# Barriers replaced by single waits, and routing transposes gathered at the end, in a linear-attention and expert kernel

**Profiler page.** One profiled execution on the slowest core, in us unless ns is written; L12 is line 12 of the kernel. 1 busy time (PEld: TensorE's weight loads), 2 busy tenths in 40 slices (PEclk: granted clock), 3 DMA queues, 4 the chain that ended last, 5 costly groups with the idle time before them and its releaser, 6 DMA issues.

```text
span 10143.8 us, 108852 instructions; the slowest of 8 cores (10109.4 to 10143.8 us)
## 1 busy us (share of the span) xinstructions
PE 7078.0 (70%) x31653; PEld 2986.2 (29%) x31653; DVE 2684.1 (26%) x5526; ACT 2141.9 (21%) x3592; POOL 3153.2 (31%) x2673
## 2 busy tenths in 40 slices
PE   2333333788888736888888358888885488888863
PEld 1111111333333312333333123333332233333321
DVE  2333333122222153222221432222213422222225
ACT  0000000222222201222222012222221022222220
POOL 0000000344444402444444014444441044444420
PEclk7666666999999958999999579999997699999975
DMA  2000000444434402444444113333332133333320
GB/s 51 23 19 17 23 19 17 78 64 64 64 63 64 66 25 49 63 64 64 64 64 65 44 36 63 63 63 63 64 64 52 34 63 63 63 63 63 63 42 25
DMA packets 466838, 527.78 MB, mean 52 GB/s; under 512 B 11479, under 2 KB 388314, under 8 KB 466266
## 3 DMA queue, kind: packets, MB, share of 16 engines
q0 software_dynamic: 358848, 436.23, 27.2%
q1 hardware_dynamic: 107418, 84.59, 2.7%
HBM read 923.18 MB, written 33.82 MB: 94 GB/s over the span
## 4 chain that ended last, share of the span: by engine, by line
PE 54%; DVE 15%; POOL 14%; issue 7%; ACT 5%; DMA 4%; DVEq 1%; ACTq 0%; POOLq 0%; SPq 0%
PE bank L242 53%; POOL mixed L551 13%; ACT scr_f L543 3%; DVE scr_bf L591 2%; DVE scr_bf L523 2%; DMA scr_f<-x_fm 1%; DMA scr_bf<-q_scr 1%; DVE scr_bf L527 1%; DVEq L37 1%; DVE scr_bf L596 1%; DVE scr_bf L594 1%; DMA xn_scr<-scr_bf 1%; DVE scr_bf L588 1%; DVE scr_bf L632 1%; DVE scr_bf L351 0%
## 5 line engine op out<-in xcount | busy, mean ns | idle before, releaser
L242 PE MATMUL bank<-xq_bf,wbuf 128*128 128x512 bf16 x17408 | 3813.9, 380 | 15.8 <-DMA wbuf<-dw_all 15.8
L551 POOL TENSOR_TENSOR mixed<-scr_f,mixed 128x512 f32<-128x512 f32 x2112 | 2670.8, 1265 | 3658.0 <-ACT scr_f L543 3389.3
L242 PE MATMUL bank<-scr_bf,wbuf 128*128 128x512 bf16 (+1 forms) x9728 | 2305.5, 374 | 994.3 <-DVE scr_bf L527 415.3
L242 PEld LDWEIGHTS bank<-xq_bf,wbuf 128*128 128x128 bf16 x17408 | 1695.2, 98 | 2104.2 <-issue 92.4
L543 ACT ACTIVATE scr_f<-bank 128x512 f32<-128x512 f32 x2176 | 1299.9, 597 | 2387.2 <-POOL mixed L551 1268.5
L523 DVE TENSOR_TENSOR scr_bf<-bank,scr_bf 128x512 bf16<-128x512 f32 x1024 | 707.7, 691 | 3707.2 <-PE bank L242 3683.1
L242 PEld LDWEIGHTS bank<-scr_bf,wbuf 128*128 128x128 bf16 x9728 | 835.9, 98 | 2470.8 <-issue 1856.9
L514 ACT ACTIVATE scr_bf<-bank 128x512 bf16<-128x512 f32 x1088 | 649.8, 597 | 2493.7 <-PE bank L242 2414.1
L527 DVE TENSOR_TENSOR scr_bf<-scr_bf 128x512 bf16<-128x512 bf16 x1024 | 435.3, 425 | 109.5 <-DVE scr_bf L523 4.2
L496 DVE CAST scr_bf<-bank 128x512 bf16<-128x512 f32 x128 | 88.5, 692 | 1328.1 <-PE bank L242 1328.1
L606 POOL CAST scr_bf<-scr_f 128x2048 bf16<-128x2048 f32 x16 | 30.3, 1892 | 1294.4 <-DVE scr_f L603 1294.4
(11 more groups left out here) (129 smaller groups left out, 2464.3 us busy)
## 6 DMA issues: line engine op xcount, KB each, us to landing
wbuf<-gw_all POOLq DMA_DIRECT2D x136, 1024.0 KB, 10.9
wbuf<-uw_all POOLq DMA_DIRECT2D x136, 1024.0 KB, 15.3
wbuf<-dw_all POOLq DMA_DIRECT2D x136, 1024.0 KB, 19.5
scr_f<-x_fm SPq DMA_DIRECT2D x32, 1024.0 KB, 7.6
out_fm<-scr_f SPq DMA_DIRECT2D x16, 1024.0 KB, 5.2
xn_scr<-scr_bf SPq DMA_DIRECT2D x16, 512.0 KB, 3.0
q_scr<-scr_bf SPq DMA_DIRECT2D x16, 512.0 KB, 2.9
xq_bf<-xn_scr SPq DMA_DIRECT2D x4, 2048.0 KB, 9.9
```

What stands on the lines that cost most here:

```text
L242: return lambda e_, o=bk_ap, l=lhsT, r=rhs, st=first, sp=last: e_.matmul(o, l, r, start=st, stop=sp, skip_group_check=True)
L551: ph = P(lambda e_, hc=hc, tt=tt: e_.tensor_tensor(mixed[:, hc, tt * 512:(tt + 1) * 512], evB[hc % 2], mixed[:, hc, tt * 512:(tt + 1) * 51 ...
```

**Old kernel.**

| what | value |
|---|---|
| median of 3 executions | 10694.73 us (10132.87 to 10704.05) |
| the profiled execution's own time | 10145.31 us |
| its span, slowest core | 10143.8 us |
| mean granted TensorE clock, core 7 | 0.872 |
| TensorE busy | 7078.0 us (70%) |
| VectorE, ScalarE, GpSimd busy | 2684.1, 2141.9, 3153.2 us |
| projection tiles, 100 to 1250 us: TensorE and VectorE busy, clock | 388.80 and 395.59 of 1150 us, 0.65 |
| expert stage and part of an output stage, 3600 to 5500 us: TensorE busy, clock | 1500.61 of 1900 us, 0.93 |

**Computes.**

```python
xn = _layernorm(x)                                   # x: [8, 4096, 1024]
Q = sigmoid(xn @ W_Q); K = sigmoid(xn @ W_K); V = xn @ W_V      # 16 heads of 64
KV = einsum('bnhk,bnhv->bhkv', K, V); k_sum = K.sum(axis=1)
num = einsum('bnhk,bhkv->bnhv', Q, KV)
den = einsum('bnhk,bhk->bnh', Q, k_sum)[..., None] + 1e-08
s = _layernorm((num / den).reshape(B, N, 1024) @ W_fc + xn) * gamma + beta
# router: sigmoid scores of 32 experts in 4 groups, best 2 groups, best 4 experts,
# weights normed to sum 2.5; every expert: down(silu(gate(xn)) * up(xn)), inner size 512
g = silu(sum_over_experts(weight * expert(xn)) + shared_expert(xn))
x = x + s * g
```

**Modification.** It does four things. The barrier at the end of each projection tile and the waits of the x load on all engines are replaced by waits on the operations that last used each buffer. K and V alternate between PSUM banks 5 and 4, instead of both halves using bank 5. The routing weights are cast into a buffer `w_all` that holds all 32 halves, and the 32 transposes and stores follow after the last tile. In the output stage the q loads are issued two tiles ahead and only the last of the four tiles ends in a barrier.

```diff
     for t in range(NT):
         par = t % 2
-        w_extra = []
-        if t >= 2:
-            sn = bar_hist[t - 2]
-            w_extra = [(s_pe, sn[0]), (s_v, sn[1]), (s_s, sn[2]), (s_p, sn[3])]
         ldx = DL(lambda e_, t=t, par=par: e_.dma_start(
             out=xA[par][:],
             in_=x_h[:, t * 256:(t + 1) * 256].rearrange("(c p) t -> p c t", p=128)),
-            d_x[par], *w_extra)
+            d_x[par], (s_p, A_xa[par][0]), (s_v, A_xa[par][1]))
...
         pv = P(lambda e_, par=par: e_.tensor_copy(xbA[:], xA[par][:]),
-               (d_x[par], ldx), (d_st, d_st.n))
+               (d_x[par], ldx), (d_st, d_st.n), (s_v, A_v2), (s_pe, A_g2))
...
             for fh in range(2):
-                bank_reset(5)
-                gk = M([mm(bank[5][:], 5, tok(xnbA, ic), wkv[:, ic, fh * 512:(fh + 1) * 512],
-                           ic == 0, ic == 7) for ic in range(8)], (s_s, sk), (s_v, s_v.n))
+                kb = 5 if fh == 0 else 4
+                if fh == 0:
+                    kwaits = [(s_s, A_b5s), (s_v, A_b5v)]
+                else:
+                    kwaits = [(s_s, q_cons[4]), (s_v, A_b4v)]
+                gk = M([mm(bank[kb][:], kb, tok(xnbA, ic), wkv[:, ic, fh * 512:(fh + 1) * 512],
+                           ic == 0, ic == 7) for ic in range(8)], *kwaits)
...
-                gv = M([mm(bank[5][:], 5, tok(xnbA, ic), wvv[:, ic, fh * 512:(fh + 1) * 512],
-                           ic == 0, ic == 7) for ic in range(8)], (s_s, sk), (s_v, vk))
+                kb = 5 if fh == 0 else 4
+                gv = M([mm(bank[kb][:], kb, tok(xnbA, ic), wvv[:, ic, fh * 512:(fh + 1) * 512],
+                           ic == 0, ic == 7) for ic in range(8)], (s_s, sk_by[fh]))
...
-            vw = V(lambda e_: e_.tensor_scalar(wtA, wnumA, recA, 2.5, ALU.mult, ALU.mult))
-            pw = P(lambda e_: e_.tensor_copy(wtbA, wtA), (s_v, vw))
-            gtr = M([lambda e_: e_.transpose(b7bf[0:32, 0:128], wtbA, id_s[:])],
-                    (s_p, pw), (s_v, s_v.n), (s_s, s_s.n))
-            vwe = V(lambda e_: e_.tensor_copy(wemA, b7bf[0:32, 0:128]),
-                    (s_pe, gtr), (d_st, d_st.n))
-            DT(lambda e_, t=t, sti=sti: e_.dma_start(
-                out=w_scr[:, (2 * t + sti) * 128:(2 * t + sti + 1) * 128], in_=wemA),
-                d_st, (s_v, vwe))
-        bar_hist.append(cbar())
+            vw = V(lambda e_: e_.tensor_scalar(wtA, wnumA, recA, 2.5, ALU.mult, ALU.mult),
+                   (s_p, A_pw))
+            A_pw = P(lambda e_, t=t, sti=sti: e_.tensor_copy(w_all[:, 2 * t + sti, :], wtA),
+                     (s_v, vw))
+
+    for sub in range(2 * NT):
+        gtr = M([lambda e_, sub=sub: e_.transpose(b7bf[0:32, 0:128], w_all[:, sub, :], id_s[:])],
+                (s_p, pw_all), (s_v, vwe), (s_s, gq7))
+        vwe = V(lambda e_, sub=sub: e_.tensor_copy(wemA, b7bf[0:32, 0:128]),
+                (s_pe, gtr), (d_st, d_st.n))
+        DT(lambda e_, sub=sub: e_.dma_start(
+            out=w_scr[:, sub * 128:(sub + 1) * 128], in_=wemA), d_st, (s_v, vwe))
...
+        ldq_pre[0] = DL(lambda e_, q=q: e_.dma_start(
+            out=qtC[0][:],
...
+        ldq_pre[1] = DL(lambda e_, q=q: e_.dma_start(
+            out=qtC[1][:],
...
         for ct in range(4):
...
-            ldq_ = DL(lambda e_, gt=gt, par=par: e_.dma_start(
-                out=qtC[par][:],
-                in_=q_scr[:, gt * 256:(gt + 1) * 256].rearrange("(c p) t -> p c t", p=128)),
-                d_qt[par], (d_st, d_st.n), (s_v, s_v.n), (s_pe, s_pe.n), (s_s, s_s.n), (s_p, s_p.n))
+            ldq_ = ldq_pre[ct]
...
+            if ct + 2 < 4:
+                ldq_pre[ct + 2] = DL(lambda e_, gt=gt, par=par: e_.dma_start(
+                    out=qtC[par][:],
+                    in_=q_scr[:, (gt + 2) * 256:(gt + 3) * 256].rearrange("(c p) t -> p c t", p=128)),
+                    d_qt[par], (s_pe, qt_free[par]))
...
-            cbar()
+            if ct == 3:
+                cbar()
```

More of the change, by code:

```diff
@@ L140, in build_core @@
     wtbA = SB[:, 12296:12328]
+    w_all = r3(SB[:, 12544:13568], 32)
     wemA = SB[0:32, 12328:12456]
@@ L273, in build_core @@
     cbar()
-    bar_hist = []
-    kv_first = [True]
     kv_banks = [(0, 0), (0, 1), (0, 2), (1, 0), (1, 1), (1, 2), (2, 0), (2, 1)]
+    q_cons = {4: 0, 7: 0}
+    A_xa = [[0, 0], [0, 0]]
+    A_v2 = 0
+    A_g2 = 0
+    A_vf = 0
+    A_pc = 0
+    A_grt1 = 0
+    A_b5s = 0
+    A_b5v = 0
+    A_b4v = 0
+    A_b6 = 0
+    A_pw = 0
+    A_sc = 0
     for t in range(NT):
         par = t % 2
-        w_extra = []
-        if t >= 2:
-            sn = bar_hist[t - 2]
-            w_extra = [(s_pe, sn[0]), (s_v, sn[1]), (s_s, sn[2]), (s_p, sn[3])]
         ldx = DL(lambda e_, t=t, par=par: e_.dma_start(
@@ L287, in build_core @@
             in_=x_h[:, t * 256:(t + 1) * 256].rearrange("(c p) t -> p c t", p=128)),
-            d_x[par], *w_extra)
+            d_x[par], (s_p, A_xa[par][0]), (s_v, A_xa[par][1]))
         pv = P(lambda e_, par=par: e_.tensor_copy(xbA[:], xA[par][:]),
-               (d_x[par], ldx), (d_st, d_st.n))
+               (d_x[par], ldx), (d_st, d_st.n), (s_v, A_v2), (s_pe, A_g2))
         v2 = V(lambda e_: e_.tensor_tensor(x2A[:], xbA[:], xbA[:], ALU.mult), (s_p, pv))
-        bank_reset(3)
+        A_v2 = v2
         g1 = M([mm(bank[3][0:1, 0:256], 3, onesb[:], xbA[:, c, :], c == 0, c == 7)
-                for c in range(8)], (s_p, pv))
+                for c in range(8)], (s_p, pv), (s_v, A_vf))
         g2 = M([mm(bank[3][0:1, 256:512], 3, onesb[:], x2A[:, c, :], c == 0, c == 7)
                 for c in range(8)], (s_v, v2))
+        A_g2 = g2
         V(lambda e_: e_.tensor_single_scalar(slA[0], bank[3][0:1, 0:256], 1.0 / D, ALU.mult),
@@ L311, in build_core @@
         bb3 = bank[3][:, 256:512].unsqueeze(1).to_broadcast([128, 8, 256])
-        V(lambda e_, par=par, ab3=ab3: e_.tensor_tensor(xn1A[:], xA[par][:], ab3, ALU.mult),
-          (s_pe, gb))
+        xn1m = V(lambda e_, par=par, ab3=ab3: e_.tensor_tensor(xn1A[:], xA[par][:], ab3, ALU.mult),
+                 (s_pe, gb), (s_p, A_pc))
+        A_xa[par][1] = xn1m
         vf = V(lambda e_, bb3=bb3: e_.tensor_tensor(xnfA[:], xn1A[:], bb3, ALU.add))
-        pc = P(lambda e_: e_.tensor_copy(xnbA[:], xnfA[:]), (s_v, vf), (d_st, d_st.n))
+        A_vf = vf
+        pc = P(lambda e_: e_.tensor_copy(xnbA[:], xnfA[:]), (s_v, vf), (d_st, d_st.n),
+               (s_pe, A_grt1))
+        A_pc = pc
+        A_xa[par][0] = pv
         vl = V(lambda e_: e_.tensor_tensor(xnlA[:], xnfA[:], xnbA[:], ALU.subtract), (s_p, pc))
@@ L321, in build_core @@
         sq = s_s.n
-        q_cons = {4: s_s.n, 7: s_s.n}
         for oc in range(8):
             qbk = 4 if oc % 2 == 0 else 7
+            w4 = [(s_v, A_b4v)] if qbk == 4 else []
             gq = M([mm(bank[qbk][:, 0:256], qbk, wqv[:, ic, oc * 128:(oc + 1) * 128],
                        xnbA[:, ic, :], ic == 0, ic == 7) for ic in range(8)],
-                   (s_p, pc), (d_wi, gw_init), (s_s, q_cons[qbk]))
+                   (s_p, pc), (d_wi, gw_init), (s_s, q_cons[qbk]), *w4)
             extra = [(d_st, d_st.n)] if oc == 0 else []
@@ L338, in tok @@
                 return ap[:, ic, sti * 128:(sti + 1) * 128]
-            sk = s_s.n
+            sk_by = {}
             for fh in range(2):
-                bank_reset(5)
-                gk = M([mm(bank[5][:], 5, tok(xnbA, ic), wkv[:, ic, fh * 512:(fh + 1) * 512],
-                           ic == 0, ic == 7) for ic in range(8)], (s_s, sk), (s_v, s_v.n))
-                sk = S(lambda e_, fh=fh: e_.activation(ktmA[:, fh * 512:(fh + 1) * 512],
-                                                       bank[5][:], AF.Sigmoid), (s_pe, gk))
-            vk = s_v.n
+                kb = 5 if fh == 0 else 4
[5 more added lines that the diff above has]
+                           ic == 0, ic == 7) for ic in range(8)], *kwaits)
+                sk_by[fh] = S(lambda e_, fh=fh, kb=kb: e_.activation(
+                    ktmA[:, fh * 512:(fh + 1) * 512], bank[kb][:], AF.Sigmoid), (s_pe, gk))
+            A_b5s = sk_by[0]
+            q_cons[4] = sk_by[1]
+            sk = sk_by[1]
+            vk = 0
             for fh in range(2):
-                bank_reset(5)
-                gv = M([mm(bank[5][:], 5, tok(xnbA, ic), wvv[:, ic, fh * 512:(fh + 1) * 512],
-                           ic == 0, ic == 7) for ic in range(8)], (s_s, sk), (s_v, vk))
-                vk = V(lambda e_, fh=fh: e_.tensor_copy(
+                kb = 5 if fh == 0 else 4
+                gv = M([mm(bank[kb][:], kb, tok(xnbA, ic), wvv[:, ic, fh * 512:(fh + 1) * 512],
+                           ic == 0, ic == 7) for ic in range(8)], (s_s, sk_by[fh]))
+                vk = V(lambda e_, fh=fh, kb=kb: e_.tensor_copy(
                     vexA[:, fh * 4:(fh + 1) * 4, 0:128],
-                    bank[5][:].rearrange("p (c t) -> p c t", t=128)), (s_pe, gv))
+                    bank[kb][:].rearrange("p (c t) -> p c t", t=128)), (s_pe, gv))
```

(76 more changed lines are left out.)

**After the run.** Change in run time: -4.3%.

| what | before | after |
|---|---|---|
| median | 10418.67 us, 10 runs (10131.35 to 10863.92) | 9747.57 us, 8 runs (9674.85 to 10266.51) |
| ratio after / before | | 0.957, 95% interval 0.9505 to 0.9634 |
| core 7: span, mean granted TensorE clock | 10143.8 us, 0.872 | 9656.7 us, 0.888 |
| projection stage ends (first copy of the KV sums), core 7 | 1770.4 us | 1427.2 us |
| first gating activation of the output stage, core 7 | 3526.5 us | 3180.1 us |

One remark on the numbers: in some executions of either kernel the cores of one die, or of both, have a lower granted clock and longer spans (in the profiled execution after, the cores 0 to 3: 0.784 against 0.887, and from 10326.5 us), which pulls both medians up, so the ratio leaves such executions out, and spans and rows are those of cores whose clock was not lowered (core 7 for after) where nothing else is said.

The account below looks back on a forecast made before the run. It took both changed stages to be bound by one serial chain hopping between engines, not by throughput. From 10,145 us, minus 400 (projection), plus 60 (gathered transposes), minus 90 (output), it forecast about 9,710 us, range 9,610 to 9,850.

Parts of the forecast that it names:

- K and V of the second half under the first routing: Projection stage: between the two routings of a tile about 3.6 us would be left instead of 18.1, saving 14.5 us.
- The x load: Projection stage: the store's issue and the 5.22 us x load behind it leave the chain, about 7 us a tile.
- K and V in alternate banks: Projection stage, first half of a tile: the 13.4 us before the first routing lose about 4 us of gaps.
- The gathered transposes: End of the projection stage: 32 transposes in a row, each copy waiting for a store, about 1.8 us each, 60 us added.
- The output stage: Without the barrier and with q prefetched, about 7.7 us vanish at 12 of 16 output tiles, 90 us saved.
- The boundary of two tiles: Output stage: the 5.68 us q load and its surroundings between tiles, about 7.7 us, vanish at 12 of 16 tiles.
- the first tile of a quarter: Output stage: this tile still waits for its load, so no saving was counted for it.
- The way to slower: Expert stages: clock of 0.84 instead of 0.93 would add about 570 us, time near 10,280 us; chance of slower 0.01.

**Why the prediction came close in its sum, and where a term was too small.**

**The main cause.** The kernel became faster because in each of the 16 projection tiles half of the K and V work and the x load left a serial chain. A tile took 107.6 us before and 82.4 us after; with the stage's added transposes that is 343 of the 487 us that core 7 gained. The output stages gave another 138. With the transposes and their stores alone put back, a projection tile took 97.0 us; with only the K matmuls' wait for all VectorE work put back, 89.0 us; with only K and V in one bank again, 89.1 us; with only the barriers, 82.3 us.

**The time.** Forecast were 9,710 us, between 9,610 and 9,850, starting from a profiled execution of 10,145 us, a gain of 4.3%; measured were a median of 9747.57 us and a ratio of 0.957. The shortest executions took 9,675 us, 35 below the forecast, and the reason is the output stage, forecast at 90 us and measured at 138. The starting point matters as much: the first three executions of the kernel before had a median of 10694.73 us, and against that the same 9,710 us would read as a gain of 9%, twice what the ratio shows, though one of the three took 10132.87 us with the same program. A forecast should say which of the two it starts from, and mine did only in passing.

**K and V of the second half under the first routing, 14.5 us a tile: right in size, one lock overlooked.** Between two routings 4.0 us were left of 18.3 us, 14.3 saved. But the prediction said that the matmuls queue behind the transpose. They were held twice: by the transpose ahead of them in TensorE's list, and by a wait of their own for all VectorE work, which includes the routing. Put back alone, either one makes it 12.4 us between the routings again. Had the change moved the transposes and kept that wait, 8.4 of the 14.3 us would have been lost. The Trainium skill (PSUM — Partial Sum Buffer, Engine vs sequencer instructions) says that matmuls start and complete in program order; the run with the transposes back agrees, K and V starting at 699.01 us, right behind the transpose at 698.75.

**The x load, 7 us a tile: right.** The store of the routing weights stood ahead of the load in the SyncE queue. With the stores back the cast waited 8.0 us a tile for the load; without them it waits for a load only in the first tile.

**K and V in alternate banks, 4 us a tile: right for the first half, short in scope.** With the bank alone put back, the first half of a tile took some 3.5 us longer. But the time between the routings also grew, by 3.3 us, since the last V group can't start until VectorE, busy with the routing, has emptied the bank. The alternation is part of what makes the 14.5 us possible, and undoing it alone costs 6.7 us a tile.

**The gathered transposes, 60 us added: right**, 57 us measured, 1.8 us each.

**The output stage, 90 us: the term that was mis-sized.** On core 7 the four output stages gave 138 us. The boundary of two tiles was priced right (7.7 us, 7.6 measured, 12 times). The step that failed is the sum of the stage: it held only the boundaries and put the rest of a tile at nothing. What it left out was a changed wait in the output projection: its second group of matmuls no longer waits for VectorE's addition of the first. The line is in the full diff, and I did not price it. Put back alone it costs 2.7 us a tile, 16 times 43 us: 0.8 us is the pause itself, and 1.3 us are matmuls at the lower clock, which was at 0.50 for 7.1 us between the first and the last of the 64 matmuls instead of 3.8. So the first tile of a quarter, which I took as unchanged, gained too: from the first gating to the addition of x it took 102.3, 101.6, 99.6 and 91.9 us before and 97.3, 96.3, 97.7 and 89.2 us after, 3.7 us less in the mean, the 2.7 of this wait among them.

**The barriers.** The change's most visible part is worth nothing in the projection stage: with them back the tile takes 82.3 us. The next tile's first cast stands behind the routing's cast on GpSimd in either case, and starts 0.13 us after it without a barrier. In the output stage they cost 1.8 us a tile.

**The way to slower, a lower clock in the expert stages:** it didn't occur. The first of them took 1497.86 us of TensorE time at a clock of 0.99 before and 1497.74 us at 0.99 after. The 0.93 from which this rival was reckoned was misread as the expert stage's clock: the stretch also held a part of an output stage, whose clock is lower.

**What to carry to other kernels.**

Ask of each wait not only what it names but what stands ahead of it in its engine's list: a 0.3 us transpose and an 8 KB store held back over 8 us of matmuls and a 7 us load, while the barrier beside them cost nothing. When work is to slip under another engine's chain, find every lock on it, the list position, the explicit wait and the buffer that must be emptied, since any one of them keeps all or part of it in place. Price every changed wait of a diff, small ones too, by the clock level in the rows behind it and not by its own length.

**What the runs showed of the hardware that I had not expected.**

A pause of 0.8 us after the first eight of 64 matmuls kept TensorE at 0.50 for 7.1 us between the first and the last of them instead of 3.8 (means of 16 and 12 tiles), and they took 11.2 us, the pause included, instead of 9.1. The Trainium skill (TensorE: Matmul & The Clock Gate, What's actually happening) calls the lower clock the default, which activity lifts; this case agrees, with 0.50 at the start of these 64 matmuls in every tile read, before and after, and 1.00 at their end.

The costs of the parts, each undone alone, are not the parts of a sum. 6.6 us for K's wait, 14.6 for the transposes with their stores and 6.7 for the banks make 27.9 us a tile, more than the 25.3 us that a tile lost, since the wait and the transpose hold the same work.
